# Denominators of the memory by columns: one-column products, a small reciprocal and broadcast products in place of a wide product and a wide reciprocal

## The chip, the cores and the metric

One Trainium2 chip, all 8 cores, one launch. Each core computes its own two sequences; the cores don't exchange anything. The metric is the device time of the slowest core, in microseconds. TensorE is the matrix engine, VectorE and ScalarE the elementwise engines, GpSimd and SyncE issue most transfers.

## What is computed

A layer of attention with a linear memory, then a layer of two matrix products, both behind a layer norm and with a residual. Cut to what matters here:

```python
x = hidden_states                                  # (16, 2048, 1024), 2 sequences a core
n = layernorm(x)
q, k, v = split(n @ Wq.T), split(n @ Wk.T), split(n @ Wv.T)    # 4 heads of 256
attn = softmax(causal(q @ k.T)) @ v
sq = elu(q) + 1.0
A_mem = (sq @ mem) / (sq @ z + 1e-06)              # mem (4, 256, 256), z (4, 256, 1)
g = sigmoid(betas)
x = x + (g * A_mem + (1.0 - g) * attn) @ Wo.T + bo
n2 = layernorm(x)
x = x + (n2 @ W1.T + b1) @ W2.T + b2               # weights of this core's group
```

The change is about the denominator `sq @ z + 1e-06`: one number for each token and head.

## The kernel before

Everything is kept transposed: features lie on the 128 partitions, tokens along the free axis, 512 tokens (a block) at a time, 8 blocks a core. The kernel has four stages, one after the other, with one instruction list per engine written out by hand and semaphores between them: setup (the product of W1 and W2 and the split of weights into a high and a low bf16 part), projection (q, k, v and the memory term), attention, and tail (output product, second layer norm, the folded layer). The change is within the projection.

The projection runs over blocks `n` (8) and groups `i` (24 a block). A group is one 128x512 tile of q (i below 8), k (8 to 15) or v (16 to 23): 24 matmuls in bf16 (8 chunks of the features, 3 products of high and low parts each) into one of four PSUM banks, `T % 4` with `T = 24 n + i`. ScalarE copies it out as bf16 (the high part, L632), VectorE writes the difference (the low part, L682), GpSimd stores both. For q tiles ScalarE also takes the exponential (L637) and VectorE makes `sq` in `sqf` (L691, L694) and its product with `z` in `zb` (L701, L706), the sum over the two tiles of a head. `sq` is split into high and low parts too (`sq_hi` L612, `sq_lo` L653).

The memory term of head `a` (32 of them, `4 n + h`) follows two q tiles: `a_mem(a)` on TensorE stands behind groups 3, 5, 7 and 9 of each block. It is 12 bf16 matmuls into banks 4 and 5 (the numerators) and one fp32 matmul of a matrix of ones with `zb` into bank 6 (L743): all 128 rows of that bank hold the same denominators. `den_copy(a)` on ScalarE (L615) copies the bank to `denb` and adds 1e-6, `am_out(a)` on VectorE (L656) takes its reciprocal over 128x512 (L659) and multiplies the two numerators with it and the gate (L665), `store_am(a)` on GpSimd stores them. The three stand in front of group 4, 6, 8 or 10 in their engines' lists. `a_mem(a + 1)` waits for `am_out(a)` (`dve_am`), since the banks are used again.

Other work in the same lists: the layer norm of the next block. `stat_pe` (L280) broadcasts its mean and its factor over the partitions, by fp32 products of a broadcast column with the identity `idnf`, behind groups 1 and 4; `stat_copy` (L294) brings them to SBUF. From group 8 on VectorE subtracts and multiplies (L225, L229), ScalarE casts the high part (`ln_hi`, L237) and VectorE writes the low part (L242), one chunk a group. In the list of ScalarE `ln_hi` of group 8 stands at the end of that group's work.

In other stages the lines L1096 and L1105 of the attention do with the softmax's denominators what the change does here: one-column products of `psr` with ones, a reciprocal of 4 columns (L978), a scaling (L982) and products of a broadcast column with the identity. L525 in the setup has eight one-column products.

Of the kernel before, what the change touches and what calls it, by code (L numbers as in the profile page):

```python
# [8 lines left out]
AF = mybir.ActivationFunctionType  # L9
OP = mybir.AluOpType  # L10
# [16 lines left out]
def _build_nc():  # L27
# [42 lines left out]
    def sb(stack, n, w, dt=F32):  # L70
        return stack.enter_context(nc.sbuf_tensor(n, [128, w], dt))

    def sem(n):
        return es.enter_context(nc.semaphore(n))
# [5 lines left out]
    idnf = sb(es, "idnf", 128)  # L80
# [3 lines left out]
    onesf = sb(es, "onesf", 128)  # L84
# [6 lines left out]
    small = sb(es, "small", 2)  # L91
    pb = [es.enter_context(nc.psum_tensor(f"pb{i}", [128, 512], F32))
          for i in range(8)]
# [55 lines left out]
    dve_sq = sem("dve_sq")  # L149
    act_sqh = sem("act_sqh")  # L150
    dve_sql = sem("dve_sql")
    dve_t = sem("dve_t")
    pe_am = sem("pe_am")
    act_den = sem("act_den")
# [58 lines left out]
    xT = sb(ea, "xT", 4096)  # L213
    xnat = sb(ea, "xnat", 1024)
    bst = sb(ea, "bst", 12)
    mv = [sb(ea, f"mv{i}", 8) for i in range(2)]
    sd1 = [sb(ea, f"sd1_{i}", 4) for i in range(2)]
    rs1 = [sb(ea, f"rs1_{i}", 4) for i in range(2)]
# [387 lines left out]
    def proj_scalar(e):  # L606
        def sq_hi(n, i):
            u, h = 8 * n + i, i // 2
            e.wait_ge(dve_sq, u + 1)
            if 4 * n + h >= 2:  # L610
                e.wait_ge(pe_am, 4 * n + h - 1)
            e.copy(sqhl[2 * (h % 2) + i % 2][:, 0:512],  # L612
                   sqf[i % 2][:]).then_inc(act_sqh, 1)

        def den_copy(a):  # L615
            e.wait_ge(pe_am, a + 1)
            if a >= 1:
                e.wait_ge(dve_am, 2 * a)
            e.activation(denb[:], pb[6][:], AF.Identity, bias=small[:, 1:2]
                         ).then_inc(act_den, 1)  # L620

        for n in range(NBLK):
            for i in range(24):
                T = 24 * n + i
                if i in (4, 6):
                    den_copy(4 * n + i // 2 - 2)
                if i in (8, 10):
                    den_copy(4 * n + i // 2 - 2)
                e.wait_ge(pe_qkv, T + 1)
                if T >= 4:  # L630
                    e.wait_ge(st_qkv[T % 4], stored(T))
                e.copy(qst[T % 4][:, 0:512], pb[T % 4][:]).then_inc(act_hi, 1)  # L632
                if i < 8:
                    u = 8 * n + i
                    if u >= 2:
                        e.wait_ge(dve_sq, u - 1)
                    e.activation(eb[i % 2][:], pb[T % 4][:], AF.Exp  # L637
                                 ).then_inc(act_e, 1)
                if i in (3, 6) and n + 1 < NBLK:
                    stat_copy(e, n + 1, i // 6, pb[7])  # L640
                if 1 <= i <= 8:
                    sq_hi(n, i - 1)
                if 8 <= i < 16 and n + 1 < NBLK:
                    ln_hi(e, n + 1, i - 8, lnr[(n + 1) % 2])
                if i == 21 and n + 2 < NBLK:
                    stat_sd(e, n + 2)

    def proj_vector(e):
        def sq_lo(n, i):
            u, h = 8 * n + i, i // 2  # L650
            e.wait_ge(act_sqh, u + 1)
            t = sqhl[2 * (h % 2) + i % 2]
            e.tensor_tensor(t[:, 512:1024], sqf[i % 2][:], t[:, 0:512],  # L653
                            op=OP.subtract).then_inc(dve_sql, 1)

        def am_out(a):  # L656
            h = a % 4
            e.wait_ge(act_den, a + 1)
            e.reciprocal(denb[:], denb[:]).then_inc(dve_rz, 1)  # L659
            e.wait_ge(dve_rz, a + 1)  # L660
            for c in range(2):
                k = 2 * (a % 2) + c
                if a >= 2:
                    e.wait_ge(st_am[k], 16 * (a // 2))
                e.scalar_tensor_tensor(amb[k][:], pb[4 + c][:],  # L665
                                       gt[:, h:h + 1], denb[:],
                                       op0=OP.mult, op1=OP.mult
                                       ).then_inc(dve_am, 1)

        for n in range(NBLK):  # L670
            for i in range(24):
                T = 24 * n + i
                u = 8 * n + i
                if i in (4, 6):
                    am_out(4 * n + i // 2 - 2)
                if i in (8, 10):
                    am_out(4 * n + i // 2 - 2)
                if i < 8:
                    e.wait_ge(act_e, u + 1)
                else:  # L680
                    e.wait_ge(act_hi, T + 1)
                e.tensor_tensor(qst[T % 4][:, 512:1024], pb[T % 4][:],  # L682
                                qst[T % 4][:, 0:512], op=OP.subtract
                                ).then_inc(dve_lo, 1)
                if T == 0:
                    e.wait_ge(st_wo, 16 * 8)
                    for k in range(8):
                        e.wait_ge(st_m[k], 32)
                if i < 8:
                    h, a = i // 2, 4 * n + i // 2  # L690
                    e.tensor_scalar(eb[i % 2][:], eb[i % 2][:], 1.0, None,  # L691
                                    op0=OP.min).then_inc(dve_e, 1)
                    e.wait_ge(dve_e, u + 1)
                    e.scalar_tensor_tensor(sqf[i % 2][:], pb[T % 4][:], 0.0,  # L694
                                           eb[i % 2][:], op0=OP.max,
                                           op1=OP.add).then_inc(dve_sq, 1)
                    e.wait_ge(dve_sq, u + 1)
                    if i % 2 == 0:
                        if a >= 2:
                            e.wait_ge(pe_am, a - 1)  # L700
                        e.tensor_scalar(zb[h % 2][:], sqf[0][:],  # L701
                                        zT[:, 2 * h:2 * h + 1], None,
                                        op0=OP.mult).then_inc(dve_t, 1)
                    else:
                        e.wait_ge(dve_t, u)
                        e.scalar_tensor_tensor(zb[h % 2][:], sqf[1][:],  # L706
                                               zT[:, 2 * h + 1:2 * h + 2],
                                               zb[h % 2][:], op0=OP.mult,
                                               op1=OP.add).then_inc(dve_t, 1)
                if 1 <= i <= 8:  # L710
                    sq_lo(n, i - 1)
                if n + 1 < NBLK:
                    if 8 <= i < 16:
                        ln_sub(e, n + 1, i - 8, lnr[(n + 1) % 2])
                    if 9 <= i < 17:
                        ln_lo(e, n + 1, i - 9, lnr[(n + 1) % 2])
                if n + 2 < NBLK:
                    if 17 <= i < 21:
                        stat_tile(e, 4 * (n + 2) + i - 17)
                    if i == 22:  # L720
                        stat_rs(e, n + 2)

    def proj_tensor(e):
        def a_mem(a):
            h = a % 4
            e.wait_ge(dve_sql, 2 * a + 2)
            if a == 0:
                e.wait_ge(dve_be, 1)
                e.wait_ge(dve_m, 15)
            if a >= 1:  # L730
                e.wait_ge(dve_am, 2 * a)
            for c in range(2):
                for k in range(2):
                    for p in range(3):
                        o = (p // 2) * 2048 + (2 * h + k) * 256 + c * 128
                        inst = e.matmul(  # L736
                            pb[4 + c][:], memhl[:, o:o + 128],
                            sqhl[2 * (h % 2) + k][:, (p % 2) * 512:
                                                  (p % 2) * 512 + 512],
                            start=(k == 0 and p == 0),  # L740
                            stop=(k == 1 and p == 2))
            e.wait_ge(dve_t, 2 * a + 2)
            e.matmul(pb[6][:], onesf[:], zb[h % 2][:], start=True,  # L743
                     stop=True).then_inc(pe_am, 1)

        for n in range(NBLK):
            lnt = lnr[n % 2]
            for i in range(24):
# [28 lines left out]
                    a_mem(4 * n + (i - 3) // 2)  # L777
                if i == 9:
                    a_mem(4 * n + 3)

    def proj_gpsimd(e):
        def store_am(a):
# [7 lines left out]
        for n in range(NBLK):  # L790
            b, t = n // 4, n % 4
            for i in range(24):
# [9 lines left out]
                else:  # L802
                    tt, oh = t * 4 + (i - 16) // 2, i % 2
                    for k in range(2):
                        e.dma_start(out=v_s[b, 2 * oh + k][:, :, tt, :],
                                    in_=q[:, :, k * 256:k * 256 + 256]
                                    ).then_inc(st_qkv[T % 4], 16)
                if i in (4, 6):
                    store_am(4 * n + i // 2 - 2)
                if i in (8, 10):  # L810
                    store_am(4 * n + i // 2 - 2)

    e2.close()
    ea.close()
# [670 lines left out]
```

## Time and profile before

| | |
|---|---|
| median of 3 runs | 3026.48 us (3022.42 to 3028.54) |
| the profiled execution | 3049.88 us, of which the slowest core's span is 3048.3 us |
| spans of the 8 cores | 3021.1 to 3048.3 us |
| TensorE busy | 2993.2 us (98%) |
| VectorE busy | 1748.6 us (57%) |
| ScalarE, GpSimd busy | 1025.2 us (34%), 966.6 us (32%) |
| mean DMA rate | 106 GB/s |

How to read it: all rows are of one execution on the slowest core, number 6. Names of engines: PE is TensorE's matmuls, PEld its weight loads, DVE is VectorE, ACT is ScalarE, POOL is GpSimd. An fp32 product is recorded as two passes, each with a weight load and a matmul. Matmul records overlap, so a single one's duration is longer than what it adds; the chain of work gives the time from one step to the next.

### The profile page before, as it was taken

To read this page: it belongs to the slowest core of one execution; us is meant where nothing else is said; L and a number is where in the kernel's file an instruction comes from. 1 tells how busy PE (TensorE), PEld (TensorE's weight loads), DVE (VectorE), ACT (ScalarE), POOL (GpSimd) and SP (SyncE) were. 2 spreads that over 40 slices of the span, in tenths; PEclk is the share of its full clock that TensorE was granted. 3 is DMA by queue.
4 is the path that set the end of the run, shared out by engine and by line. 5 is a ranking of instruction groups with operands and counts; after the bars stand their busy time and mean duration, and the time that the engine had idled before them with its cause. 6 is when DMAs were issued, how large, how long until landed. Compare 5 with 4: busy or idle time off the path is not lost.

```text
span 3048.3 us, 45116 instructions; the slowest of 8 cores (3021.1 to 3048.3 us)
## 1 busy us (share of the span) xinstructions
PE 2993.2 (98%) x14704; PEld 1454.3 (48%) x14704; DVE 1748.6 (57%) x2540; ACT 1025.2 (34%) x1861; POOL 966.6 (32%) x992
## 2 busy tenths in 40 slices
PE   8989999999999999999999999999998999999998
PEld 3444444444444444444455555555554444444443
DVE  5556664636364645535288888888887343323332
ACT  3334431222222221212166666666664111101110
POOL 0000022121212121121146667656767332223221
PEclk8899999999999999999999999999999999999999
DMA  7777833132323232212442333223324322222101
GB/s 209 200 222 198 239 110 113 65 109 70 107 69 108 71 109 80 90 59 67 155 141 70 108 101 133 76 90 119 117 93 127 99 83 77 77 80 76 52 18 49
DMA packets 102646, 322.91 MB, mean 106 GB/s; under 512 B 14864, under 2 KB 16144, under 8 KB 96016
## 3 DMA queue, kind: packets, MB, share of 16 engines
q1 hardware_dynamic: 73360, 227.73, 24.4%
q0 software_dynamic: 29056, 92.30, 8.9%
q8 instruction: 121, 1.98, 0.3%
q14 instruction: 109, 0.89, 0.1%
HBM read 210.93 MB, written 109.05 MB: 105 GB/s over the span
## 4 chain that ended last, share of the span: by engine, by line
PE 95%; DVE 1%; issue 1%; POOL 1%; DMA 0%; ACT 0%; SPq 0%; DVEq 0%; ACTq 0%; POOLq 0%
PE pb L765 33%; PE pb L1046 11%; PE pb L515 11%; PE pb L1083 11%; PE pb L1317 11%; PE pb L1337 11%; PE pb L736 3%; PE pb L1063 1%; PE pb L1105 1%; PE pb L743 1%; PE pb L1096 1%; POOL ssac L1390 1%; DVE pring L1011 1%; DMA w1f<-w 0%; PE pb L1026 0%
## 5 line engine op out<-in xcount | busy, mean ns | idle before, releaser
L765 PE MATMUL pb<-ln,ra 128*128 128x512 bf16 x2560 | 644.4, 380 | 0.0
L1124 POOL TENSOR_TENSOR psr<-psr,sring 128x512 f32<-128x512 f32 (+3 forms) x288 | 351.4, 1220 | 206.5 <-ACT sring L948 196.2
L682 DVE TENSOR_TENSOR qst<-pb,qst 128x512 bf16<-128x512 f32 x192 | 132.7, 691 | 484.9 <-ACT qst L632 336.7
L765 PEld LDWEIGHTS pb<-ln,ra 128*128 128x128 bf16 x2560 | 251.2, 98 | 310.9 <-issue 21.0
L515 PE MATMUL pb<-w2hl,w1hl 128*128 128x512 bf16 x1536 | 359.6, 401 | 21.1 <-DVE w2hl L437 20.4
L632 ACT CAST qst<-pb 128x512 bf16<-128x512 f32 x192 | 112.6, 586 | 687.6 <-PE pb L765 687.6
L765 PE MATMUL pb<-rb,ln 128*128 128x512 bf16 x1536 | 332.8, 379 | 0.0
L1011 DVE TENSOR_TENSOR pring<-sring,pring 128x512 bf16<-128x512 f32 (+1 forms) x320 | 319.9, 1000 | 0.0
L798 POOL DMA_DIRECT2D qk_s<-qst x128 | 88.1, 688 | 654.9 <-DVE qst L682 654.9
L1337 PE MATMUL pb<-ln,rb 128*128 128x512 bf16 x1344 | 293.5, 379 | 0.0
L515 PEld LDWEIGHTS pb<-w2hl,w1hl 128*128 128x128 bf16 x1536 | 156.2, 102 | 223.6 <-issue 103.7
L765 PEld LDWEIGHTS pb<-rb,ln 128*128 128x128 bf16 x1536 | 150.3, 98 | 181.2
L971 DVE TENSOR_TENSOR mxr<-pb,mxr 128x512 f32<-128x512 f32 (+3 forms) x288 | 171.5, 595 | 103.9 <-ACT sring L935 102.9
L935 ACT COPY sring<-pb 128x512 f32<-128x512 f32 (+1 forms) x320 | 166.8, 521 | 177.9 <-PE pb L1046 81.6
L1083 PE MATMUL pb<-pring,rb 128*128 128x512 bf16 (+2 forms) x960 | 204.7, 351 | 5.8 <-DVE pring L1011 4.9
L1337 PEld LDWEIGHTS pb<-ln,rb 128*128 128x128 bf16 x1344 | 131.5, 98 | 163.3 <-issue 8.0
L946 ACT ACTIVATE pring<-sring 128x512 bf16<-128x512 f32 (+1 forms) x320 | 182.2, 569 | 76.7 <-DVE sring L997 69.1
L1083 PE MATMUL pb<-pring,ra 128*128 128x512 bf16 (+2 forms) x960 | 204.8, 350 | 0.5 <-DVE pring L1011 0.5
L1046 PE MATMUL pb<-rb 128*128 128x512 bf16 (+2 forms) x960 | 205.1, 350 | 0.0
L1046 PE MATMUL pb<-ra 128*128 128x512 bf16 (+2 forms) x960 | 201.1, 349 | 0.2 <-DVE mxr L971 0.2
L765 PE MATMUL pb<-ln,rb 128*128 128x512 bf16 x512 | 194.0, 379 | 0.0
L997 DVE TENSOR_TENSOR sring<-sring,pb 128x512 f32<-128x512 f32 (+1 forms) x320 | 190.2, 594 | 0.0
(120 smaller groups left out, 3710.4 us busy)
## 6 DMA issues: line engine op xcount, KB each, us to landing
w1f<-w SPq DMA_DIRECT2D x64, 512.0 KB, 4.0
qk_s<-qst POOLq DMA_DIRECT2D x128, 256.0 KB, 2.5
w2f<-w2t SPq DMA_DIRECT2D x64, 256.0 KB, 4.4
xnat<-x SPq DMA_DIRECT2D x32, 512.0 KB, 4.3
xT<-xt SPq DMA_DIRECT2D x64, 256.0 KB, 8.1
am_s<-amb POOLq DMA_DIRECT2D x64, 256.0 KB, 4.0
v_s<-qst POOLq DMA_DIRECT2D x128, 128.0 KB, 2.4
ra<-qk_s SPq DMA_DIRECT2D x16, 1024.0 KB, 12.0
```

Source lines behind the costliest of these rows:

```text
L515: inst = e.matmul(pb[it][:], a_, b_, start=(c == 0 and p == 0), stop=(c == NI - 1 and p == 2))
L765: inst = e.matmul(pb[T % 4][:], st_, mv_, start=(c == 0 and p == 0), stop=(c == NCH - 1 and p == 2))
L935: e.copy(sl(g, c0), pb[g % 3][:, c0:512]).then_inc(act_s, 1)
L946: e.activation(pl(g, 0, c0), sl(g, c0), AF.Exp).then_inc(act_ph, 1)
L971: e.tensor_tensor(mx[:, c0:512], pb[g % 3][:, c0:512], mx[:, c0:512], op=OP.max).then_inc(dve_mx, 1)
L997: e.tensor_tensor(sl(g, c0), sl(g, c0), pb[(3, 7)[n % 2]][:, c0:512], op=OP.subtract).then_inc(dve_sub, 1)
L1011: e.tensor_tensor(pl(g, 1, c0), sl(g, c0), pl(g, 0, c0), op=OP.subtract).then_inc(dve_pl, 1)
L1046: inst = e.matmul(pb[g % 3][:, c0:512], reg[:, ko:ko + 128], reg[:, qo + c0:qo + 512], start=(c == 0 and p == 0), stop=(c == 1 and p == 2 ...
L1083: inst = e.matmul(pb[4 + c][:, c0:512], reg[:, vo:vo + 128], pl(g, p % 2, c0), start=(i == 0 and p == 0), stop=(g == LAST[n] and p == 2))
L1124: e.tensor_tensor(ps[:, c0:512], ps[:, c0:512], sl(g, c0), op=OP.add).then_inc(pool_sum, 1)
L1317: inst = e.matmul(bank[:], ra[:, so:so + 128], reg[:, mo:mo + 512], start=(c == 0 and p == 0), stop=(c == NCH - 1 and p == 2))
L1337: inst = e.matmul(bank[:], rb[:, so:so + 128], ln_tile(n, p % 2, c), start=(c == 0 and p == 0), stop=(c == NCH - 1 and p == 2))
```

## The change

The denominators are made as columns. `a_mem` ends with four fp32 products of a 128x128 piece of `zb` with one column of ones, so that the first 4 columns of bank 6 hold the denominators of 512 tokens, tokens on the partitions. `den_inv(a)` on VectorE, in front of group 4, 6, 8 or 10, adds 1e-6 to these 4 columns and takes the reciprocal of 4 columns. `den_rows(a)` on TensorE, behind group 4, 6, 8 or 10, multiplies each of the 4 columns, broadcast to 128x128, with the identity, which lays the reciprocals out over bank 6 again. `den_copy` on ScalarE is a plain copy then, `am_out` on VectorE has no reciprocal, and both, with `store_am` on GpSimd, stand one group later: in front of group 5, 7, 9 or 11.

```diff
@@ -149,6 +149,8 @@
     dve_sq = sem("dve_sq")
     act_sqh = sem("act_sqh")
     dve_sql = sem("dve_sql")
+    dve_dz = sem("dve_dz")
+    pe_rz = sem("pe_rz")
     dve_t = sem("dve_t")
     pe_am = sem("pe_am")
     act_den = sem("act_den")
@@ -213,6 +215,7 @@
     xT = sb(ea, "xT", 4096)
     xnat = sb(ea, "xnat", 1024)
     bst = sb(ea, "bst", 12)
+    dcz = sb(ea, "dcz", 8)
     mv = [sb(ea, f"mv{i}", 8) for i in range(2)]
     sd1 = [sb(ea, f"sd1_{i}", 4) for i in range(2)]
     rs1 = [sb(ea, f"rs1_{i}", 4) for i in range(2)]
@@ -613,19 +616,16 @@
                    sqf[i % 2][:]).then_inc(act_sqh, 1)
 
         def den_copy(a):
-            e.wait_ge(pe_am, a + 1)
+            e.wait_ge(pe_rz, a + 1)
             if a >= 1:
                 e.wait_ge(dve_am, 2 * a)
-            e.activation(denb[:], pb[6][:], AF.Identity, bias=small[:, 1:2]
-                         ).then_inc(act_den, 1)
+            e.copy(denb[:], pb[6][:]).then_inc(act_den, 1)
 
         for n in range(NBLK):
             for i in range(24):
                 T = 24 * n + i
-                if i in (4, 6):
-                    den_copy(4 * n + i // 2 - 2)
-                if i in (8, 10):
-                    den_copy(4 * n + i // 2 - 2)
+                if i in (5, 7, 9, 11):
+                    den_copy(4 * n + (i - 5) // 2)
                 e.wait_ge(pe_qkv, T + 1)
                 if T >= 4:
                     e.wait_ge(st_qkv[T % 4], stored(T))
@@ -653,11 +653,18 @@
             e.tensor_tensor(t[:, 512:1024], sqf[i % 2][:], t[:, 0:512],
                             op=OP.subtract).then_inc(dve_sql, 1)
 
+        def den_inv(a):
+            e.wait_ge(pe_am, a + 1)
+            if a >= 1:
+                e.wait_ge(pe_rz, a)
+            e.tensor_scalar(dcz[:, 0:4], pb[6][:, 0:4], 1e-6, None,
+                            op0=OP.add).then_inc(dve_dz, 1)
+            e.wait_ge(dve_dz, a + 1)
+            e.reciprocal(dcz[:, 4:8], dcz[:, 0:4]).then_inc(dve_rz, 1)
+
         def am_out(a):
             h = a % 4
             e.wait_ge(act_den, a + 1)
-            e.reciprocal(denb[:], denb[:]).then_inc(dve_rz, 1)
-            e.wait_ge(dve_rz, a + 1)
             for c in range(2):
                 k = 2 * (a % 2) + c
                 if a >= 2:
@@ -671,10 +678,10 @@
             for i in range(24):
                 T = 24 * n + i
                 u = 8 * n + i
-                if i in (4, 6):
-                    am_out(4 * n + i // 2 - 2)
-                if i in (8, 10):
-                    am_out(4 * n + i // 2 - 2)
+                if i in (4, 6, 8, 10):
+                    den_inv(4 * n + (i - 4) // 2)
+                if i in (5, 7, 9, 11):
+                    am_out(4 * n + (i - 5) // 2)
                 if i < 8:
                     e.wait_ge(act_e, u + 1)
                 else:
@@ -740,8 +747,19 @@
                             start=(k == 0 and p == 0),
                             stop=(k == 1 and p == 2))
             e.wait_ge(dve_t, 2 * a + 2)
-            e.matmul(pb[6][:], onesf[:], zb[h % 2][:], start=True,
-                     stop=True).then_inc(pe_am, 1)
+            for t in range(4):
+                inst = e.matmul(pb[6][:, t:t + 1],
+                                zb[h % 2][:, t * 128:t * 128 + 128],
+                                onesf[:, 0:1], start=True, stop=True)
+            inst.then_inc(pe_am, 1)
+
+        def den_rows(a):
+            e.wait_ge(dve_rz, a + 1)
+            for t in range(4):
+                inst = e.matmul(pb[6][:, t * 128:t * 128 + 128],
+                                dcz[:, 4 + t:5 + t].broadcast_to([128, 128]),
+                                idnf[:], start=True, stop=True)
+            inst.then_inc(pe_rz, 1)
 
         for n in range(NBLK):
             lnt = lnr[n % 2]
@@ -777,6 +795,8 @@
                     a_mem(4 * n + (i - 3) // 2)
                 if i == 9:
                     a_mem(4 * n + 3)
+                if i in (4, 6, 8, 10):
+                    den_rows(4 * n + (i - 4) // 2)
 
     def proj_gpsimd(e):
         def store_am(a):
@@ -805,10 +825,8 @@
                         e.dma_start(out=v_s[b, 2 * oh + k][:, :, tt, :],
                                     in_=q[:, :, k * 256:k * 256 + 256]
                                     ).then_inc(st_qkv[T % 4], 16)
-                if i in (4, 6):
-                    store_am(4 * n + i // 2 - 2)
-                if i in (8, 10):
-                    store_am(4 * n + i // 2 - 2)
+                if i in (5, 7, 9, 11):
+                    store_am(4 * n + (i - 5) // 2)
 
     e2.close()
     ea.close()
```

## Rows read from the trace of the kernel before

**Rows 1.** The page, busy time, share of the span and instructions of each engine

```profile
PE 2993.2 (98%) x14704; PEld 1454.3 (48%) x14704; DVE 1748.6 (57%) x2540; ACT 1025.2 (34%) x1861; POOL 966.6 (32%) x992
```

**Rows 2.** Busy time by stage: PE, PEld, DVE, ACT, POOL (instructions), clock, DMA

```profile
390.00:1510.00 1120.00, 1120.00 (x5172) 515.15 (x5173) 568.03 (x790) 258.53 (x440) 215.65 (x320) 1.00 0.28 90
```

**Rows 3.** All waits of TensorE from 385 to 1520 us

```profile
PE pb L525 <- DVE mst L426: 4.9, 1, 4.9
```

**Rows 4.** The chain from 543 to 612 us: start, length, what

```profile
557.47 5.18 PE pb L765 x24
562.65 0.89 PE pb L284 x8
563.54 5.18 PE pb L765 x24
568.72 2.59 PE pb L736 x12
571.31 0.86 PE pb L743 x2
572.17 10.36 PE pb L765 x48
...
585.98 10.36 PE pb L765 x48
```

**Rows 5.** The instructions that touch `denb`: ns min/median/max, first and last start

```profile
L659 DVE RECIPROCAL denb<-denb x32: 3343/3346/3354, 418.7 to 1438.3; 128x512 f32<-128x512 f32 x32
```

**Rows 6.** The chain from 1575 to 1600 us, then TensorE's groups by shape

```profile
1579.10 0.84 PE pb L1096 x8
...
1582.56 0.89 PE pb L1105 x8
...
L1096 PE MATMUL pb<-onesf,psr 128*128 128x1 f32 x256 | 32.4, 248 | 1.4 <-POOL psr L1124 1.4
```

**Rows 7.** TensorE in order of time, setup's end and attention, with the chain

```profile
387.26 3.14 PE L525 MATMUL pb<-onesf,bacc 128*128 128x1 f32 x16 [4.94 <-DVE mst L426]
...
1577.27 0.50 PE L1046 MATMUL pb<-ra 128*128 128x128 bf16 x6
...
1577.43 0.34 PE pb L1046 x6
```

**Rows 8.** VectorE in order of time, from 570 to 612 us

```profile
578.68 0.69 DVE L682 TENSOR_TENSOR qst<-pb,qst 128x512 bf16<-128x512 f32 x1 [0.41 <-ACT eb L637]
...
581.19 0.67 DVE L653 TENSOR_TENSOR sqhl<-sqf,sqhl 128x512 bf16<-128x512 f32 x1
...
590.67 1.41 DVE L665 SCALAR_TENSOR_TENSOR amb<-pb,gt,denb 128x512 f32<-128x512 f32 x2 [0.18 <-DVE denb L659]
592.00 0.69 DVE L682 TENSOR_TENSOR qst<-pb,qst 128x512 bf16<-128x512 f32 x1
...
593.99 0.69 DVE L229 TENSOR_TENSOR xT<-xT,rB 128x512 f32<-128x512 f32 x1
597.17 0.69 DVE L682 TENSOR_TENSOR qst<-pb,qst 128x512 bf16<-128x512 f32 x1 [2.49 <-ACT qst L632]
...
600.73 3.35 DVE L659 RECIPROCAL denb<-denb 128x512 f32<-128x512 f32 x1 [0.87 <-ACT denb L619]
```

**Rows 9.** ScalarE in order of time, from 570 to 612 us

```profile
594.82 0.62 ACT L237 CAST ln<-xT 128x512 bf16<-128x512 f32 x1 [2.42 <-DVE xT L229]
596.48 0.59 ACT L632 CAST qst<-pb 128x512 bf16<-128x512 f32 x1 [1.04 <-PE pb L765]
599.40 0.62 ACT L237 CAST ln<-xT 128x512 bf16<-128x512 f32 x1 [2.33 <-DVE xT L229]
599.94 0.69 ACT L619 ACTIVATE denb<-pb,small 128x512 f32<-128x512 f32 x1
```

**Rows 10.** All engines in order of time, from 2346 to 2350.5 us

```profile
2348.45 0.18 DVE L978 RECIPROCAL dcol<-pb 128x4 f32<-128x4 f32 x1 [1.61 <-PE pb L1096]
...
2348.81 0.29 DVE L982 TENSOR_SCALAR dcol<-dcol,gt 128x4 f32<-128x4 f32 x1 [0.18 <-DVE dcol L978]
...
2349.25 1.13 PE L1105 MATMUL pb<-idnf,dcol 128*128 128x128 f32 x8 [0.91 <-DVE dcol L982]
```

## The prediction

> **What bounds the kernel now.** I read four views in this order. First the page's busy times: TensorE is busy for 98% of the span, every other engine for far less [rows 1]. Then the busy times by stage: the changed code runs in the projection stage, about 390 to 1510 us, and there TensorE is busy for all 1120.00 us at a granted clock of 1.00, while VectorE is busy for half of them [rows 2]. Third, TensorE's waits over that stage: one of 4.9 us, just before its first projection group, and none inside [rows 3]. Fourth the chain through one block: its steps meet to a hundredth of a microsecond, with no piece of another engine between them [rows 4]. The reader is to see that here TensorE's queue is the clock: what is added to that queue is added to the kernel, and what is taken off VectorE or ScalarE brings nothing, unless it lets TensorE wait.
>
> A block has 24 groups of 24 matmuls of 512 columns. A group takes 5.18 us, so 216 ns per matmul (durations of a single record overlap and must not be added; I take starts and the chain's pieces). After groups 3, 5, 7, 9 comes the memory of head 0, 1, 2, 3: twelve matmuls in 2.59 us, then the wide product of ones in 0.86 us [rows 4]. There are 8 blocks, so 32 heads.
>
> **VectorE's part.** Each head loses one wide reciprocal of 3.35 us [rows 5], 107 us in all, and gains an add and a reciprocal of 4 columns. The add isn't in the trace in this form; the nearest are the 4-column reciprocal and the scaling of 4 columns behind it, 0.18 and 0.29 us, with 0.18 us between them [rows 10]. So about 0.65 us for both, bounded by 0.4 and 1. They start when VectorE has done the previous group's work and the head's products have landed, and TensorE needs them one whole group later (5.18 us), so they cost nothing; if that cover were gone, each would cost up to 0.65 us. The 107 us are worth nothing either: no wait in this stage ends on VectorE [rows 3].
>
> **TensorE's part, per head.**
> - Removed: the wide product, 0.86 us [rows 4].
> - Added: four one-column products of a 128x128 fp32 tile. The attention stage does just this; its 8 passes (two for each fp32 product) take 0.84 us on the chain [rows 6]. The setup has the same shape at 3.14 us for 16 passes, 1.57 us for 8 [rows 7], but right after 4.9 us of idling. The 32 groups of the attention hold 256 records of 248 ns on average in 32.4 us [rows 6], 1.01 us a group with the overlap at its end, so 0.84 is the usual size. I take 0.84; bounds 0.84 and 1.57.
> - Added: four products of a broadcast column with the identity. The projection does exactly this for the layer norm, 0.89 us between two projection groups, and the attention stage too, 0.89 us [rows 4, 6]. I take 0.89.
>
> The net is 0.84 + 0.89 - 0.86 = +0.87 us per head, 32 x 0.87 = +27.8 us. The idea of the change is small operands instead of wide ones; but both forms of four small fp32 products take as long here as the wide one, because each of 8 passes costs 105 to 111 ns (0.84/8, 0.89/8), whether it streams 1 or 128 columns. One wide product has become two of equal price.
>
> The Trainium skill, "TensorE: Matmul & The Clock Gate", section "Back-to-back issue gap", gives 128 columns about 56 ns and up to 64 columns a floor near 25 ns; an estimate by that alone is 8 x 0.056 + 8 x 0.025 = 0.65 us for both, less than the wide product. Its section "LDWEIGHTS (loading the stationary operand)" gives 128/1.2 = 107 ns for a weight load; by that, 8 passes are 0.85 us, which is what the rows show.
>
> **Waits that move.** The next head's memory needs the previous head's output (`dve_am`), as its banks 4 to 6 are reused. Before, `am_out` stood a group earlier. Now the way is: group, broadcast products, ScalarE's copy, VectorE's two multiplies, and all of it must end within the next group. With t the end of the group in front of the broadcasts, TensorE wants to start the next memory at t + 0.89 + 5.18 = t + 6.07 [rows 4].
> - Head 1 to 2 (t = 577.35): VectorE starts the low part at t + 1.33 and ends its last step of that group, at 581.19 + 0.67, at t + 4.51. ScalarE's copy is done by then. The two multiplies take 1.41 us [rows 8], and from a VectorE result to the matmul that waits for it go 0.15 us (2349.10 to 2349.25) [rows 10]: 4.51 + 1.41 + 0.15 = t + 6.07. Exactly on time; I put 0, with 0.3 us as the upper bound.
> - Head 0 to 1: the same, but the layer norm's broadcasts (0.89 us) stand in between as well, so 0.89 us are spare. 0.
> - Head 2 to 3: behind group 8 the layer norm of the next block sets in, and ScalarE's copy now stands behind its first cast. VectorE's low part starts at t + 0.83 (596.34 to 597.17), the multiply of the layer norm 1.99 later (592.00 to 593.99), ScalarE's cast 0.83 after that, the denominator's copy 0.54 later (599.40 to 599.94), VectorE's first multiply 0.79 later, less 0.10 as a plain copy takes 0.59 and not 0.69, then 1.41 and 0.15 [rows 8 to 10]: t + 6.44. That is 0.37 us late, in 7 blocks (the last has no next layer norm): +2.6 us. Bounds 0 and 1 us each; no gain is possible, as no wait stands there now that could go [rows 3].
> - Head 3 has 15 groups before the next memory. 0.
>
> Queued behind the waits: VectorE waits for the copy at the head of groups 5, 7, 9, 11, in front of the low part of that group, which can only start 5.18 us later; ScalarE waits for the broadcasts in front of the cast of the same group. GpSimd issues the stores of a head one group later; they go round slots used again two heads later, at least 10 us. Register and wait instructions inside TensorE's queue cost nothing visible now. Nothing in setup, attention or tail changes; no DMA changes in size or number.
>
> **Sum.** +27.8 + 2.6 = +30.4 us. Against the profiled execution: 3048.3 us of span and 1.6 around it, 3049.9, become 3080.3. That execution stood 23.4 us above the median of the runs; the added work is in a stretch at full clock on both, so the same sum goes on the median: 3026.5 + 30.4 = 3056.9 us.
>
> **The rivals.**
> - B, no new wait: the orders work out some tenths better than I added them. +27.8, 3054.3 us. For it: the margin is 0.37 us out of 6. Against it: the copy really stands behind the cast.
> - C, the chain of hand-offs decides: each of the added hops takes a quarter microsecond longer, 0.5 us in all; then head 1 to 2 is 0.5 late (8 times), head 2 to 3 0.9 (7 times), 4.0 + 6.3 = +10.3 on top of 27.8: 3064.6 us. Against it: the hops that the trace has are short.
> - D, on the other side, not slower: TensorE streams the small fp32 products at the pace of their columns and hides their weight loads behind the work in front. Six bf16 matmuls of 128 columns take 0.34 us, 57 ns each [rows 7]. At that pace the broadcasts take 0.45 us and the one-column products between 0 and 0.45, together 0.45 to 0.90 against 0.86 removed: -13 to +1.3 us, middle 3020 us. It decides once the 16 passes take less than 54 ns each. Against it stand both rows at 105 and 111 ns, in the same surroundings. The rule on the issue gap quoted above, of the Trainium skill's page "TensorE: Matmul & The Clock Gate", would lead here.
> - E, the one-column products run at the setup's pace, 1.57 us: +23 on top, 3080 us. Against it: the usual size in 32 groups.
>
> That the wide reciprocal was what held the stage back, so that 107 us or a part come off, is excluded by the row of waits [rows 3].
>
> **How the numbers follow.** Chances: forecast 0.60, B 0.20, C 0.10, D 0.04, E 0.05, others 0.01. The forecast's 3057 us is the likeliest's. The range 3049 to 3067 holds the forecast, B and C with some 3 us of scatter between executions on either side. A measurement of this kernel can tell about 0.2%, 6 us, from no change: faster than 3020.4 is half of D, 0.02; the other half is within it, 0.02; slower 0.96.
>
> **What would show it right or wrong.** In the chain of the changed kernel: the column products at 0.84 us and the broadcasts at 0.89 us per head, and a block 3.9 us longer than now (0.87 x 4 = 3.5, and 0.4). In TensorE's waits: about 0.4 us on the amb multiplies seven times, none elsewhere in the stage. VectorE's busy time lower by about 95 us with no effect. The prediction is wrong if 8 passes take much less than 0.8 us, or if a wait for the small reciprocal or for amb shows up for over 0.5 us.

## The result, and the profile after

The changed kernel takes 3068.68 us in the median of its first runs (four of the five at 3061.31 to 3070.67 us, one at 3100.15) against 3024.45 us: ratio 1.0141, interval 1.0119 to 1.0163, so about 43 us slower, where 30.4 us were forecast and 3067 us was the upper end of the range. Repeated in a later session (below) the ratio is 1.0118, 1.0102 to 1.0133: about 35 us. Both agree on slower. The ratios, and the times below, leave out the executions in which one die ran over 1% longer than the other at a lower granted clock. The size needs three parts: what the projection adds, what the later stages add, and the granted clock.

The page after: the row that answers to [rows 1], and TensorE's granted clock in 40 slices, in tenths:

```profile
PE 3006.3 (98%) x15152; PEld 1498.5 (49%) x15152; DVE 1650.4 (54%) x2572; ACT 1019.9 (33%) x1861; POOL 963.0 (31%) x992
PEclk9999999999999999999999999999999999999999
```

VectorE has 98 us less to do than before, and the span is longer all the same.

The chain through one block after (start, length, what), which answers to [rows 4]; L743 is the memory's bf16 product, L751 the column products, L759 the broadcasts, L783 the projection:

```profile
549.13 5.18 PE pb L783 x24
554.31 2.59 PE pb L743 x12
556.90 0.79 PE pb L751 x8
557.69 5.20 PE pb L783 x24
562.89 0.89 PE pb L759 x8
563.78 5.18 PE pb L783 x24
568.96 2.59 PE pb L743 x12
571.55 0.79 PE pb L751 x8
572.33 5.22 PE pb L783 x24
...
582.83 0.06 DVE amb L672
582.88 0.61 issue
583.49 0.75 DVE amb L672
584.24 0.14 issue
584.38 2.75 PE pb L743 x12
587.13 0.79 PE pb L751 x8
587.91 5.20 PE pb L783 x24
593.12 0.89 PE pb L759 x8
594.01 31.08 PE pb L783 x144
```

The wide product of 0.86 us is gone, 0.79 and 0.89 us have come, and in one place of the block, before the fourth head's memory, the chain leaves TensorE for ScalarE and VectorE. TensorE's waits over the stage, which answer to [rows 3]:

```profile
PE pb L743 <- DVE amb L672: 3.3, 7, 0.8
```

Seven waits, one for each block but the last, all before the fourth head's memory. In order of time they are 0.37, 0.77, four times 0.43 and once 0.42 us; the first two:

```profile
440.19 2.75 PE L743 MATMUL pb<-sqhl,memhl 128*128 128x512 bf16 x12 [0.37 <-DVE amb L672]
584.38 2.75 PE L743 MATMUL pb<-sqhl,memhl 128*128 128x512 bf16 x12 [0.77 <-DVE amb L672]
```

The block shown in the chain is the second, which has the longest wait and isn't typical. How the wait comes about stands in the rows of VectorE and then ScalarE, in order of time, for the same block; they answer to [rows 8, 9]:

```profile
578.72 0.69 DVE L689 TENSOR_TENSOR qst<-pb,qst 128x512 bf16<-128x512 f32 x1 [4.72 <-ACT qst L632]
579.33 0.68 DVE L653 TENSOR_TENSOR sqhl<-sqf,sqhl 128x512 bf16<-128x512 f32 x1
579.93 0.68 DVE L228 TENSOR_TENSOR xT<-xT,mB 128x512 f32<-128x512 f32 x1
580.72 0.69 DVE L232 TENSOR_TENSOR xT<-xT,rB 128x512 f32<-128x512 f32 x1
582.83 1.41 DVE L672 SCALAR_TENSOR_TENSOR amb<-pb,gt,denb 128x512 f32<-128x512 f32 x2 [1.42 <-ACT denb L622]
...
577.68 0.58 ACT L632 CAST qst<-pb 128x512 bf16<-128x512 f32 x1 [6.99 <-PE pb L783]
578.16 0.62 ACT L615 CAST sqhl<-sqf 128x512 bf16<-128x512 f32 x1
581.55 0.62 ACT L240 CAST ln<-xT 128x512 bf16<-128x512 f32 x1 [2.77 <-DVE xT L232]
582.08 0.58 ACT L622 COPY denb<-pb 128x512 f32<-128x512 f32 x1
583.75 0.58 ACT L632 CAST qst<-pb 128x512 bf16<-128x512 f32 x1 [1.10 <-PE pb L783]
```

The denominators have been in bank 6 since 578.44 us (577.55 + 0.89), but ScalarE copies them at 582.08 only: its list has the layer norm's cast (L240) in front, and that waits for VectorE's multiply (L232). VectorE in turn waits 1.42 us for the copy and ends its two multiplies at 584.24. TensorE could have started at 583.62 (578.44 and one group of 5.18).

Stages by their first matmuls, means over the cores (the second profiles are from later sessions, each on a chip of its own):

| us | start of projection | projection | attention | tail |
|---|---|---|---|---|
| before, first profile, cores 0 to 5 | 365.7 | 1119.4 | 837.5 to 846.8 | 694.7 to 716.0 |
| changed, first profile | 367.0 | 1151.0 | 832.6 to 847.4 | 698.7 |
| before, second profile | 366.2 | 1119.4 | 831.6 | 697.4 |
| changed, second profile | 366.4 | 1150.8 | 833.4 | 699.0 |

Cores 6 and 7 are left out of the first row, as the projection begins there at 390.3 and 389.4 us. Their granted clock was low in the setup; core 6, whose rows the prediction was made from (columns as in [rows 2]):

```profile
0.00:100.00 100.00, 89.56 (x334) 36.82 (x335) 55.05 (x79) 35.25 (x45) 0.62 (x8) 0.84 0.74 212
```

### The profile page after: what moved, and what is told of

The parts are those of the page before. It is cut to its first block, busy times and chain, and to the rows that moved or that the text cites. A ratio compares the mean times of both kernels' runs of the same rounds, so it can differ in the third digit from the quotient of the medians.

```text
span 3067.1 us, 46139 instructions; the slowest of 8 cores (3046.0 to 3067.1 us)
## 1 busy us (share of the span) xinstructions
PE 3006.3 (98%) x15152; PEld 1498.5 (49%) x15152; DVE 1650.4 (54%) x2572; ACT 1019.9 (33%) x1861; POOL 963.0 (31%) x992
## 4 chain that ended last, share of the span: by engine, by line
PE 90%; DVE 3%; issue 2%; DMA 2%; ACT 1%; POOL 1%; SPq 0%; DVEq 0%; ACTq 0%; POOLq 0%
PE pb L783 31%; PE pb L1335 11%; PE pb L1064 10%; PE pb L1355 10%; PE pb L1101 10%; PE pb L518 8%; PE pb L743 3%; DMA wo_s<-wost 2%; PE pb L1081 1%; DVE pring L1029 1%; PE pb L1123 1%; PE pb L751 1%; PE pb L759 1%; POOL ssac L1408 1%; PE pb L1114 1%
## 5 line engine op out<-in xcount | busy, mean ns | idle before, releaser
L783 PE MATMUL pb<-ln,ra 128*128 128x512 bf16 x2560 | 646.1, 380 | 0.0
L783 PEld LDWEIGHTS pb<-ln,ra 128*128 128x128 bf16 x2560 | 251.5, 99 | 287.6 <-issue 3.3
L518 PE MATMUL pb<-w2hl,w1hl 128*128 128x512 bf16 x1536 | 337.6, 383 | 20.1 <-DVE w2hl L440 19.4
L783 PE MATMUL pb<-rb,ln 128*128 128x512 bf16 x1536 | 332.8, 379 | 0.0
L783 PEld LDWEIGHTS pb<-rb,ln 128*128 128x128 bf16 x1536 | 150.3, 98 | 181.2
L783 PE MATMUL pb<-ln,rb 128*128 128x512 bf16 x512 | 194.0, 379 | 0.0
```

Source lines behind the costliest of these rows:

```text
L518: inst = e.matmul(pb[it][:], a_, b_, start=(c == 0 and p == 0), stop=(c == NI - 1 and p == 2))
L783: inst = e.matmul(pb[T % 4][:], st_, mv_, start=(c == 0 and p == 0), stop=(c == NCH - 1 and p == 2))
```

## The experiments

**Once more, the changed kernel.** The edit is none.

> The changed kernel once more, in five rounds. Theory 1: the change costs what the projection stage shows, 31 us (1119.5 us before, 1150.8 after), and the other 12 of the 44 us between the medians are scatter of the granted clock in setup and attention from one execution to the next; then the ratio comes down towards 1.0103 (+31 us). Theory 2: the changed code also costs clock outside its stage; then it stays at 1.0141 (+43 us).

Measured: 3054 to 3056 us against 3018 to 3023 before, ratio 1.0118 (1.0102 to 1.0133). That is 35 us, between the 31 and the 43: theory 2's 1.0141 lies outside the interval, theory 1's 1.0103 at its very end. The kernel before was run once more as well, for its profile, where I expected a projection of 1119.4 us, the changed kernel's tail and 832 to 834 us of attention; it has 1119.4, a tail 1.6 us shorter than the changed kernel's, and 831.6. The stages say where the 35 us are: projection +31.4 (1150.8 against 1119.4), attention +1.8, tail +1.6. So of the 12 us that theory 1 called scatter about 8 are gone in the later session, and 3 to 4 us stand outside the projection, which theory 1 had not.

Where those 8 were: in the first profile the cores of one die take 845.9 to 847.4 us for the attention, against 832.6 to 839.8 on the other die. Core 7 and core 2 over that stage (columns as in [rows 2]):

```profile
1522.00:2363.00 841.00, 831.18 (x4841) 470.66 (x4839) 705.52 (x1117) 527.66 (x1083) 538.06 (x443) 0.98 0.31 105
...
1513.00:2342.00 829.00, 812.71 (x4758) 466.98 (x4845) 702.29 (x1117) 527.86 (x1084) 540.68 (x444) 1.00 0.30 107
```

The same work at a granted clock of 0.98 and of 1.00, some 13 us apart. The kernel before shows it as well in its first profile (846.8 us on core 0, 837.5 on core 4), and another kernel below has 859.9 us on two cores beside 832 on six. The time is that of the slowest core, so such an episode counts in full. That the changed kernel met more of it in its first session was not found again in the later one; why, stays open.

**The broadcasts alone, and the column products alone,** both as additions to the kernel before, with no new wait:

```diff
             e.wait_ge(dve_t, 2 * a + 2)
+            for t in range(4):
+                e.matmul(pb[6][:, t * 128:t * 128 + 128],
+                         onesf[:, t:t + 1].broadcast_to([128, 128]),
+                         idnf[:], start=True, stop=True)
             e.matmul(pb[6][:], onesf[:], zb[h % 2][:], start=True,
```

> The kernel before, with four broadcast-column products a head put into TensorE's list just ahead of the wide product, their result overwritten; nothing else is changed, no wait is added. It prices the broadcasts alone. Both theories: 0.89 us a head on the chain, 28.5 us in the stage. Theory 1: time +28.5 us, 1.0094. Theory 2, work added to TensorE here costs clock elsewhere: over 1.0125. Rival D (the weight loads hide and only columns count, 0.45 us a head): +14 us, 1.0048.

```diff
             e.wait_ge(dve_t, 2 * a + 2)
+            for t in range(4):
+                e.matmul(pb[6][:, t:t + 1],
+                         zb[h % 2][:, t * 128:t * 128 + 128],
+                         onesf[:, 0:1], start=True, stop=True)
             e.matmul(pb[6][:], onesf[:], zb[h % 2][:], start=True,
```

> The kernel before, with the four one-column products a head put ahead of the wide product, their result overwritten; nothing else. It prices the column products alone. By the changed kernel's chain 0.79 us a head, 25 us in all: 3045 us. If a one-column product cost only its column and the 0.79 were an effect of the chain's reading, under 10 us.

Broadcasts: ratio 1.0098 (1.0083 to 1.0114), projection 1148.0 us, +28.6, 0.89 us a head; attention 831.9 and tail 697.7, as before. Columns: ratio 1.0103 (1.0087 to 1.0120), projection 1148.0 us, +28.6 too, where 25 were expected; attention 832.6, tail 697.2. The chain of the two, from the block's heads (first the broadcasts L744 ahead of the wide product L747, then the columns L744):

```profile
554.94 0.89 PE pb L744 x8
555.83 0.86 PE pb L747 x2
```

```profile
569.67 0.79 PE pb L744 x8
570.45 0.97 PE pb L747 x2
```

Behind the columns the wide fp32 product takes 0.11 us more (0.97 instead of 0.86), which is the difference to the 25 us expected; a projection group behind them takes only 0.02 us more (5.20 instead of 5.18 in the chain above). Theory 2 falls as it was stated, as added TensorE work costs what it takes and nothing elsewhere. So does rival D: a pass of one column costs 0.79/8 = 99 ns and one of 128 columns 111 ns. The 99 is a mean: in the changed kernel's trace the weight loads of both forms start 112 ns apart, and only the first one-column pass is shorter. In the changed kernel a head adds 0.79 + 0.02 + 0.89 - 0.86 = 0.84 us, 26.9 us in all.

**ScalarE's order at the third head.**

```diff
-                if i in (5, 7, 9, 11):
+                if i in (5, 7, 11):
                     den_copy(4 * n + (i - 5) // 2)
...
+                if i == 8:
+                    den_copy(4 * n + 2)
                 if 8 <= i < 16 and n + 1 < NBLK:
                     ln_hi(e, n + 1, i - 8, lnr[(n + 1) % 2])
```

> The changed kernel, with ScalarE's copy of the third head's denominators (den_copy of 4n+2) put ahead of its first layer-norm cast of group 8 instead of behind it. If the wait of 0.8 us before the fourth head's memory comes from that order, all 7 waits go and the stage is 5 to 6 us shorter than the changed kernel's: 1145 us, time about 0.0018 lower in ratio. If the wait comes from the hand-off itself, it stays.

Measured: projection 1146.5 us, 4.3 under the changed kernel's, ratio 1.0101 (1.0086 to 1.0117), and no wait of TensorE is left in the stage. ScalarE there:

```profile
576.60 0.62 ACT L615 CAST sqhl<-sqf 128x512 bf16<-128x512 f32 x1
577.12 0.59 ACT L622 COPY denb<-pb 128x512 f32<-128x512 f32 x1
579.98 0.62 ACT L240 CAST ln<-xT 128x512 bf16<-128x512 f32 x1 [2.28 <-DVE xT L232]
```

The copy now starts 2.9 us ahead of the cast. The seven waits came from ScalarE's order. What stays, 1146.5 - 1119.4 = 27.1 us, is the 26.9 us of passes: the projection is accounted for. The gain of 4.3 is under the 5 to 6 that I expected, as I had taken the longest wait for each of the seven.

**The wide reciprocal left out of the kernel before.**

```diff
-            e.reciprocal(denb[:], denb[:]).then_inc(dve_rz, 1)
-            e.wait_ge(dve_rz, a + 1)
```

> The kernel before without the wide reciprocals of the projection (left out, so the memory term is multiplied by the denominators): 107 us of VectorE's work gone. As TensorE's queue is the clock, no change: within 2 us of before, stage 1119 us. If VectorE held back anything, faster by up to tens of us.

Measured: projection 1119.4 us, not a tenth different. VectorE's busy time in 390 to 1480 us falls from 559.55 to 452.99 us; the rows of the kernel before (second profile) and of this one:

```profile
390.00:1480.00 1090.00, 1090.00 (x5039) 501.25 (x5038) 559.55 (x775) 252.25 (x430) 210.31 (x313) 1.00 0.27 90
```

```profile
390.00:1480.00 1090.00, 1090.00 (x5038) 501.12 (x5037) 452.99 (x743) 252.06 (x430) 210.37 (x313) 1.00 0.27 90
```

So the reciprocal was wholly hidden, as forecast. But the time did not quite stay: 1.0012 (1.0002 to 1.0022), some 3 us slower with work taken away. The attention has them in part: 833.3 us on average against 831.6, 835.5 against 832.4 on the core that takes longest, though nothing in it is changed. TensorE's waits for the softmax's scaling, before and here:

```profile
PE pb L1105 <- DVE dcol L982: 1.3, 3, 0.9
```

```profile
PE pb L1103 <- DVE dcol L980: 3.6, 6, 0.9
```

This gave a third theory for the 3 to 4 us outside the projection: single VectorE instructions start late at places that move with the length of VectorE's list.

**VectorE's list made longer, in either kernel,** by instructions of one column that nobody uses (32 in the kernel before, as in the diff; 96 in the changed kernel, by three in place of each one):

```diff
+                if 10 <= i < 14:
+                    for j in range(1):
+                        k = 4 * n + 1 * (i - 10) + j
+                        e.tensor_scalar(scr[:, k:k + 1], onesf[:, 0:1], 1e-6,
+                                        None, op0=OP.add).then_inc(dve_x, 1)
```

> The kernel before with 32 more VectorE instructions of one column (4 in each block, in groups 10 to 13, where VectorE is idle), whose results nobody uses; no wait is added and no other engine's list is touched. Attention of the kernel before takes 830.6 to 832.4 us, the changed kernel's 832.8 to 833.8, and the kernel without reciprocals, whose code after the projection is the same, 832.7 to 835.5. Theory 3: these 1 to 3 us come from where VectorE's instructions lie in its list (single instructions that start 0.35 us or more late, whose places move with its length). Then attention and tail here move by 0.5 to 3 us against before, while the projection stays at 1119.4. If the list's length doesn't matter: attention 830.6 to 832.4, tail 694.8 to 698.7 as before, time within 1 us.

> The changed kernel with 96 more VectorE instructions of one column (12 in each block, in groups 10 to 13), results unused. Theory 3: attention or tail moves by 0.5 to 3 us against the changed kernel's 833.4 and 699.0, up or down, and the late instructions are others; the projection stays at 1151 within 1 us. Without it: all stages as in the changed kernel.

Kernel before, longer: ratio 1.0000 (0.9966 to 1.0035), so inconclusive for the time. Projection 1119.5; attention 832.3 us on the six cores whose clock did not dip (831.6 before), tail 697.9 (697.4). Neither is clear of scatter, as the two kernels with only TensorE's list changed have 831.9 and 832.6, 697.7 and 697.2. The waits for the scaling did change, from 3 times and 1.3 us:

```profile
PE pb L1112 <- DVE dcol L989: 2.7, 5, 1.2
```

Changed kernel, longer: 3052.3 and 3052.6 us, 2 to 4 under the changed kernel although it does more; these are two executions on another chip, and too few for a ratio. Projection 1150.3, attention 833.1 (833.4), tail 697.3 (699.0). The softmax scaling of the last block, at the end of the attention, in the changed kernel and in the longer one:

```profile
2349.86 0.18 DVE L996 RECIPROCAL dcol<-pb 128x4 f32<-128x4 f32 x1 [1.61 <-PE pb L1114]
2350.57 1.05 DVE L1000 TENSOR_SCALAR dcol<-dcol,gt 128x4 f32<-128x4 f32 x1 [0.53 <-DVE dcol L996]
```

```profile
2351.18 0.18 DVE L1003 RECIPROCAL dcol<-pb 128x4 f32<-128x4 f32 x1 [1.61 <-PE pb L1121]
2351.54 0.29 DVE L1007 TENSOR_SCALAR dcol<-dcol,gt 128x4 f32<-128x4 f32 x1 [0.18 <-DVE dcol L1003]
```

The same two instructions, with 0.53 us between them and a duration of 1.05, against 0.18 and 0.29. The kernel before has 0.18 and 0.29 there too [rows 10]. With that, TensorE waits 2.0 us at this place in the changed kernel and 0.9 in the other two.

Which of the 32 scalings are slow (over 0.6 us) is the same on all eight cores, but for one odd one here and there: number 30 in the kernel before, 30 and 32 in the changed one, 26 and 30 in the changed one made longer. The kernels with only TensorE's list changed have the first pattern, the one with only ScalarE's order changed has the second. So the place hangs on VectorE's list, and not on TensorE's or ScalarE's; what in the chip makes an instruction late no run here shows.

The tail's 1.6 us are not this wait, which ends before the tail begins. They are the granted clock behind it. The same 3 us, which hold the tail's first matmul, in the changed kernel and in the longer one:

```profile
2352.00:2355.00 3.00, 2.78 (x12) 1.68 (x13) 1.28 (x2) 0.00 (x0) 0.80 (x1) 0.57 0.98 273
```

```profile
2352.00:2355.00 3.00, 2.95 (x17) 1.91 (x19) 1.29 (x2) 0.42 (x1) 1.80 (x2) 1.00 0.94 218
```

TensorE ran at half clock (1.2 of 2.4 GHz) for most of them after the wait of 2.0 us, and at full clock after the one of 0.9. A half-clock stretch at this place is found on 7 of 8 cores of the changed kernel and all 8 of the one with ScalarE's order changed, on one core of the kernel before and one of the longer. Summed from the clock records of the second profiles, the lower clock took 8.1 us of the changed kernel's tail and 6.5 of the tail before, 2.2 and 1.1 us of the attention: 2.7 of the 3.4 us outside the projection. No run changed that wait alone, so that the wait brings the clock down is read from the order in time.

**A version that is faster than both.** TensorE's queue is the clock, and its wide fp32 product costs as much as two passes of 0.43 us. I replaced it with two bf16 products, high and low part of `zb`. ScalarE copies the high part in front of groups 2, 4, 6 and 8, and `zb` is one buffer instead of two. First with the low part on VectorE; the diff has TensorE's part:

```diff
...
-            e.matmul(pb[6][:], onesf[:], zb[h % 2][:], start=True,
-                     stop=True).then_inc(pe_am, 1)
+            e.wait_ge(dve_zl, a + 1)
+            for t in range(2):
+                inst = e.matmul(pb[6][:], onesb[:],
+                                zhl[h % 2][:, t * 512:t * 512 + 512],
+                                start=(t == 0), stop=(t == 1))
+            inst.then_inc(pe_am, 1)
```

> The kernel before, with the wide fp32 product of ones replaced by two wide bf16 products (high and low part of the same operand); ScalarE makes the high part, VectorE the low part, one group ahead. If TensorE's queue is the clock of the stage and the other engines' work is free, each head saves 0.86 - 0.43 us, 13.8 us in all, though ScalarE and VectorE each do 32 operations more: 3010.7 us, 0.9954; up to 1 us is given back if the low part comes late at the third head. If VectorE or ScalarE matter, the time stays or rises.

Ratio 0.9987 (0.9977 to 0.9996), projection 1114.5 us: 4.9 us gained and not 13.8, nor the 12.8 with the late part that I had allowed for. TensorE's waits in the stage say where the rest is:

```profile
PE pb L759 <- DVE sqhl L664: 5.9, 17, 0.7
```

VectorE's split of `sq` comes late, as the low part of `zb` stands in front of it and the wide reciprocal (3.27 us on the chain there) in front of both. With 0.16 us for each of the 17 memories that start out of a wait (see the next section), that is 8.6 of the 8.9 us missing. Then with the low part on GpSimd:

```diff
     def proj_gpsimd(e):
+        def z_lo(a):
+            e.wait_ge(act_zh, a + 1)
+            e.tensor_tensor(zhl[a % 2][:, 512:1024], zb[:],
+                            zhl[a % 2][:, 0:512], op=OP.subtract
+                            ).then_inc(dve_zl, 1)
...
+                if i in (2, 4, 6, 8):
+                    z_lo(4 * n + i // 2 - 1)
                 e.wait_ge(dve_lo, T + 1)
```

> As the kernel with two wide bf16 products, but the low part of the operand is made by GpSimd and not by VectorE. There TensorE waited 5.9 us for VectorE's split of sq, which the low part had pushed back behind the wide reciprocal. If that was what ate the gain, the stage falls from 1114.4 to about 1106 us (13.8 us under before) and the time to 3007 us, 0.9955. If GpSimd's slower subtraction comes late itself, a wait on it shows instead.

Projection 1105.6 us, 13.8 under before, which is 0.43 us for each of 32 heads; no wait of TensorE is left in it. The time is 3008.6 against 3019.7 us, 0.9966 (0.9953 to 0.9978), some 10 us faster than the kernel before: 13.8 less 1.9 us in attention and tail. Its chain:

```profile
558.79 2.59 PE pb L749 x12
561.38 0.43 PE pb L757 x2
561.82 10.36 PE pb L781 x48
```

## Why the prediction was right and where it was wrong

- **TensorE's passes, +27.8 us: right in mechanism and nearly in size.** 26.9 us by the chain, 27.1 us with the waits taken out. The broadcasts were 0.89 as forecast; the columns 0.79 instead of 0.84, with 0.02 behind them.
- **The gain of VectorE worth nothing: right.** Taking only the reciprocal away left the projection at 1119.4 us.
- **The small reciprocal hidden: right.** It takes 0.16 and 0.18 us and TensorE never waits for it.
- **The wait at head 2 to 3, 2.6 us: right place, right number of times, right cause, too small.** The row that sums the waits has 3.3 us in the first profile; taking them out of the second gave 4.3. The first wait is the forecast 0.37 to the hundredth, and five more are 0.42 or 0.43. Two things are missing in the working. In one block, the one shown, VectorE's low part after group 8 started at t + 1.17, not t + 0.83 as in the first, a start some 0.35 us late, and the wait is 0.77. And a memory that starts out of a wait takes 2.75 and not 2.59 us: a matmul of 512 columns is recorded with 0.38 us while the next starts 0.22 us after it, and behind a wait no matmul in front covers the difference of 0.16 us. Seven of these are 1.1 us, and 3.3 + 1.1 is the 4.3 within 0.1. Head 1 to 2, forecast at exactly on time, shows no wait, nor does head 0 to 1.
- **"Nothing in setup, attention or tail changes": this step failed.** Their code did not change, but the attention took 1.8 and the tail 1.6 us more between the second profiles. VectorE's list did change, and with it which of its scalings comes late: TensorE waits 2.4 us for them instead of 1.3, and a stretch at half clock stands behind the longest wait. The late place moved again with a list made longer, and the tail was back at 697.3 us.
- **"The same sum goes on the median": this step failed as well,** and it is what took the first result out of the range. The projection of the first profile is just as long as that of the second (1151.0 and 1150.8 us); the attention of its slowest die is 13 us longer, at a granted clock of 0.98. I had looked at the clock in the stage of the change alone. The range had 3 us for scatter, while the profile at hand had cores that started the projection 23 us after the others, and the two profiles of the kernel before differ by 5 to 15 us in the attention of single cores. How much of such dips an execution meets is luck, and without them the sum with its 3.4 us missing would have stayed in the range.
- In sum, for the later session: 31.4 us in the projection (30.4 forecast), 3.4 outside. The rivals: B is out, since the waits are there. C, at 10.3 us of waits, named the right family but its added hops were not seen at head 1 to 2. D and E are out by the passes' price.

The Trainium skill, "TensorE: Matmul & The Clock Gate", section "LDWEIGHTS (loading the stationary operand)", gives 128/1.2 = 107 ns for a weight load of 128 columns. The trace agrees within 5 ns: the loads start 112 ns apart. The formula for a lone matmul in the Trainium skill's section "Back-to-back issue gap" of that page, taken alone, would have had the change gain time, and the runs show the reverse. That the load sets the price of a small fp32 product is the likeliest reading of these rows, as the price hardly moves between 1 and 128 streamed columns; no run here changed the width of the load.

## What to carry to other kernels

Where one engine is busy without a gap, price a change by that engine's list alone: here 107 us of another engine's work were worth nothing and 27 us of passes cost 27. A small fp32 product cost some 0.1 us a pass here whether it streamed 1 or 128 columns, so splitting a wide product into columns and back doubled the bill; two bf16 products in place of the wide fp32 one gained what they should, once their preparation lay on an idle engine. When an order gains a hop, look in every list that it passes for what stands in front, and read the granted clock of all stages and cores before giving a range.

## What was not expected of the hardware

- Instructions of 4 columns on VectorE that take 0.23 to 0.29 us elsewhere take 1.05 us at single places, 0.53 us instead of 0.18 behind the one before; the places move when VectorE's list grows or shrinks. Kernels with unchanged code in a stage differ there by 1 to 2 us, by this and by a short stretch at half clock behind the longer wait.
- The granted clock can dip in one stage on some cores and cost 13 to 28 us in all (846.8 or 859.9 us of attention for 832), in executions whose total is only about 1% above the fastest.
- Behind four one-column fp32 products a wide fp32 product takes 0.11 us more than by itself, a group of bf16 products only 0.02.
